# The mask's counters behind the flags, first rows in four pieces, and a first gate and up product in two passes

### Which function is being tuned?

```python
# layer 0: a 64x64 matrix per batch, then a gated FFN (512 -> 1408 -> 512, ternary weights, scales per output)
y = einsum('bct,bcd->bdt', x, L0_cond_weights[itok_B_1_198])
g = (y @ gate_w.T) * gate_s
u = (y @ up_w.T) * up_s
x = x + ((silu(g) * u) @ down_w.T) * down_s
# layer 1: H = x @ W.T plus a rank-16 adapter per batch (8 adapters), then a quantised linear
h = x @ W.T + ((x @ A[idx].T) @ Bm[idx].T) * scalings[idx]
x = x + quantised(h, absmax/127 per token) @ ternary(weight).T + bias
```

### What was edited?

GpSimd's two `iota` move from ahead of its first `partition_all_reduce` to behind the last one of the first chunk, and a further spare reduction follows them. VectorE's `make_mask`, which reads them, moves from behind hidden tile 5 of the first chunk to its end. The load of the first rows (1 MB in one DMA) becomes four DMAs, one for each pair, issued between the mixing weights, and TensorE waits for them pair by pair. The matmuls on zeros go from 20 to 12. The first tile's gate and up products, which ran gate first and then up with high and low part by turns, now run all high parts of both, and then all low parts of both.

```diff
-    WARM = 20
+    WARM = 12
@@ sync
+            def load_first_rows(pair):
+                sp.dma_start(xr[:, pair, :], x_rows[2 * pair:2 * pair + 2].rearrange("b c t -> (b c) t")
+                             ).then_inc(xr_first[pair], 16)
             sp.dma_start(mix_i[:], mix_idx_dram).then_inc(mix_idx_in, 16)
-            load_rows(0)
+            load_first_rows(0)
             sp.wait_ge(mix_idx_in, 16)
             sp.wait_ge(mixw_zero, 1)
-            for j in SP_MIX:
-                load_mix_weight(sp, 0, j)
+            for pair in range(PAIRS):
+                load_mix_weight(sp, 0, SP_MIX[pair])
+                if pair + 1 < PAIRS:
+                    load_first_rows(pair + 1)
@@ tensor
             def first_mix():
-                pe.wait_ge(xr_in, 16)
                 for pair in range(PAIRS):
+                    pe.wait_ge(xr_first[pair], 16)
                     pe.wait_ge(mixw_in[pair], 2 * 16)
...
+            def first_gate_up(exact):
+                for ready, ys, done in ((y_hi_done, ys_hi, False), (y_lo_done, ys_lo, True)):
+                    for k in range(KD):
+                        pe.wait_ge(ready, k + 1)
+                        for which, finished in ((0, gate_done), (1, up_done)):
+                            mm = pe.matmul(bank[which][:], weight(0, which, k)[exact],
+                                           ys[k] if exact else ys[k].bitcast(F32),
+                                           start=(k == 0 and not done), stop=(k == KD - 1 and done))
+                            if k == KD - 1 and done:
+                                mm.then_inc(finished, 1)
...
-                        a, b = gate(i, exact, y_lo_done if i == 0 else None)
-                        up(i, b, exact)
+                        if i == 0:
+                            first_gate_up(exact)
+                        else:
+                            a, b = gate(i, exact)
+                            up(i, b, exact)
@@ vector
-                if i == 5:
-                    make_mask()
...
             y_low(1, mix_psum)
+            make_mask()
@@ gpsimd
-            pool.iota(part_i[:, 0:1], pattern=[[0, 1]], base=0, channel_multiplier=1).then_inc(iota_done, 1)
-            pool.iota(nums_i[:], pattern=[[1, P // RANK]], base=0, channel_multiplier=0).then_inc(iota_done, 1)
             pool.wait_ge(reduce_ready, 1)
             pool.partition_all_reduce(reduce_warm[:], reduce_warm[:], P, RMAX).then_inc(reduce_ready, 1)
             for i in range(TILES):
...
             pool.partition_all_reduce(wsum[:, 1:2], wsum[:, 0:1], P, RADD).then_inc(wsum_all, 1)
+            pool.iota(part_i[:, 0:1], pattern=[[0, 1]], base=0, channel_multiplier=1).then_inc(iota_done, 1)
+            pool.iota(nums_i[:], pattern=[[1, P // RANK]], base=0, channel_multiplier=0).then_inc(iota_done, 1)
+            pool.wait_ge(reduce_ready, 2)
+            pool.partition_all_reduce(reduce_warm[:], reduce_warm[:], P, RMAX).then_inc(reduce_ready, 1)
```

More of the change, by code:

```diff
@@ L162, in adaln_ffn_kernel @@
         raw_in = [sem(f"raw_in{i}") for i in range(TILES)]
+        xr_first = [sem(f"xr_first{pair}") for pair in range(PAIRS)]
         xr_in = sem("xr_in")
@@ L361, in mix @@
             def mix(c):
-                pe.wait_ge(xr_in, (c + 1) * 16)
+                pe.wait_ge(xr_in, c * 16)
                 for pair in range(PAIRS):
@@ L375, in mix, with split_products @@
                     mm.then_inc(mix_done, 1)
-            def split_products(psum, lhs, hi, lo, exact, first, last, ready=None):
+            def split_products(psum, lhs, hi, lo, exact, first, last):
                 n = len(lhs)
                 for k in range(n):
-                    if ready is not None:
-                        pe.wait_ge(ready, k + 1)
                     for part in (hi[k], lo[k]):
@@ L395, in _, with gate @@
             ys_lo = [y_lo[:, k, :] for k in range(KD)]
-            def gate(i, exact, ready=None):
+            def gate(i, exact):
                 a, b = 2 * (i % 2), 2 * (i % 2) + 1
                 split_products(bank[a][:], [weight(i, 0, k) for k in range(KD)], ys_hi, ys_lo, exact,
-                               True, True, ready).then_inc(gate_done, 1)
+                               True, True).then_inc(gate_done, 1)
                 return a, b
+            def first_gate_up(exact):
[8 more added lines that the diff above has]
+                                mm.then_inc(finished, 1)
             def up(i, b, exact):
```

### Where does the old version spend its time?

How to read it: one execution, slowest core, us unless ns; L and a number is a source line. 1 busy time by engine, 2 the same in 40 slices (tenths; PEclk the granted TensorE clock), 3 DMA queues, 4 the chain that set the end, 5 groups by cost and what they waited for, 6 DMA issues and landing times.

```text
span 706.5 us, 8892 instructions
## 1 busy us (share of the span) xinstructions
PE 683.0 (97%) x3237; PEld 559.9 (79%) x3244; DVE 378.6 (54%) x492; ACT 202.2 (29%) x311; POOL 23.1 (3%) x35
## 2 busy tenths in 40 slices
PE   5899999999999999999999999999999999999993
PEld 3688888788887888878888788878888788887793
DVE  3487643845258261763527553483616726185448
ACT  4364322224221241213322142212422124121230
POOL 1110001000010000100001000100001000010010
PEclk9799999999999999999999999999999999999998
DMA  7375100032001220030100310002100200003001
GB/s 248 135 282 175 63 7 0 1 120 67 2 0 45 74 67 0 0 119 3 63 0 0 119 62 5 0 21 98 66 1 0 85 34 2 1 0 120 2 1 60
DMA packets 21419, 37.91 MB, mean 54 GB/s; under 512 B 6642, under 2 KB 7682, under 8 KB 21138
## 3 DMA queue, kind: packets, MB, share of 16 engines
q1 hardware_dynamic: 20834, 36.64, 15.1%
q10 hardware_dynamic: 464, 0.85, 0.4%
q0 software_dynamic: 96, 0.05, 0.1%
HBM read 29.15 MB, written 8.39 MB: 53 GB/s over the span
## 4 chain that ended last, share of the span: by engine, by line
PE 93%; DVE 3%; issue 3%; POOL 1%; ACT 0%; DVEq 0%; POOLq 0%
PE bank L384 46%; PE acc L384 22%; PE bank L423 5%; PE bank L422 5%; PE bank L421 5%; PE bank L348 4%; PE bank L453 3%; DVE per_token L773 1%; DVE per_token L781 1%; DVE h L789 0%; PE bank L594 0%; DVE h L791 0%; DVE xc L926 0%; DVE q L794 0%; PE bank L591 0%
## 5 line engine op out<-in xcount | busy, mean ns | idle before, releaser
L384 PE MATMUL bank<-y_hi,ffn 128*128 128x512 f32 x704 | 277.1, 394 | 8.1 <-POOL flags L953 7.5
L384 PE MATMUL bank<-y_lo,ffn 128*128 128x512 f32 x704 | 275.4, 391 | 0.0
L384 PEld LDWEIGHTS bank<-y_hi,ffn 128*128 128x128 f32 x704 | 133.1, 189 | 37.4 <-issue 9.1
L384 PEld LDWEIGHTS bank<-y_lo,ffn 128*128 128x128 f32 x704 | 133.0, 189 | 27.7
L384 PE MATMUL acc<-hid_hi,ffn 128*128 128x512 f32 x348 | 136.0, 391 | 0.0
L384 PE MATMUL acc<-hid_lo,ffn 128*128 128x512 f32 x348 | 135.4, 389 | 0.0
L732 DVE SCALAR_TENSOR_TENSOR hid<-bank,vecs,gated 128x512 f32<-128x512 f32 x88 | 65.3, 742 | 104.3 <-PE bank L384 104.1
L645 ACT ACTIVATE hid_hi<-hid 128x512 fp32r<-128x512 f32 x88 | 55.6, 632 | 187.1 <-DVE hid L732 184.1
L636 ACT ACTIVATE gated<-bank,vecs 128x512 f32<-128x512 f32 x88 | 60.6, 688 | 140.6 <-PE bank L384 140.5
L738 DVE TENSOR_TENSOR hid_lo<-hid,hid_hi 128x512 fp32r<-128x512 f32 x88 | 60.9, 692 | 65.7 <-ACT hid_hi L645 65.7
L773 DVE TENSOR_REDUCE per_token<-h 128x512 f32<-128x2048 f32 (+2 forms) x10 | 31.0, 3097 | 88.4 <-ACT h L649 88.4
(11 more groups left out here) (121 smaller groups left out, 558.0 us busy)
## 6 DMA issues: line engine op xcount, KB each, us to landing
xr<-x_rows SPq DMA_DIRECT2D x8, 1024.0 KB, 5.2
xc<-x_cols SPq DMA_DIRECT2D x32, 256.0 KB, 3.6
out<-xc SPq DMA_DIRECT2D x28, 256.0 KB, 2.0
xc<-ffn_w SPq DMA_DIRECT2D x4, 768.0 KB, 4.4
w_stage<-ffn_w SPq DMA_DIRECT2D x3, 768.0 KB, 5.8
h<-ffn_w SPq DMA_DIRECT2D x3, 768.0 KB, 4.9
per_token<-qw_t SPq DMA_DIRECT2D x1, 1024.0 KB, 7.4
w_stage<-w_t SPq DMA_DIRECT2D x1, 1024.0 KB, 7.6
```

The source lines that it names most:

```text
L384: mm = pe.matmul(psum, lhs[k][exact], part if exact else part.bitcast(F32), start=first and k == 0 and part is hi[k], stop=last and k == n ...
```

### How long did it take before?

| what | value |
|---|---|
| time, median of 3 | 707.93 us |
| the profiled execution: its own time | 708.69 us |
| the profiled execution: its span | 706.5 us |
| mean granted TensorE clock | 0.989 |
| TensorE (matmul) busy | 683.0 us, 97% of the span |
| VectorE busy | 378.6 us, 54% |
| ScalarE busy | 202.2 us, 29% |
| GpSimd busy | 23.1 us, 3% |
| chain of waits that ended last, by engine | PE 93%, DVE 3%, issue 3%, POOL 1% |
| granted clock in the first four slices of 17.66 us, tenths | 9, 7, 9, 9 |

### What was predicted before the run?

The prediction took GpSimd's late first flag to bound the start: 707.9 - 6.4 (earlier start) - 1.3 (clock) gave some 700.2 us, or 698.9 if the clock stays up. It expected 700.0 us, range 697.0 to 704.0.

### Did it help?

Change in run time: -1.2%.

| | before | after |
|---|---|---|
| median time | 707.76 us (4 runs) | 699.11 us (698.70 to 699.63, 4 runs) |
| the profiled execution: time, span | 708.69, 706.5 us | 698.70, 696.5 us |
| ratio to before | | 0.9879, 95% interval 0.9862 to 0.9896 |

The change takes 8.65 us (1.2%) off, clear of the measurement's noise. Three rows of the page after: the busy time of each engine, then TensorE's busy tenths and the granted clock, in slices of 17.4 us. The first slices were 5 and 8 tenths busy before and are 7 and 9 now, and the 7 in the clock is gone.

What follows compares the result with a forecast made beforehand.

Steps and rivals of the forecast that it cites:

- That GpSimd, not TensorE, bounds the start: Before the first gate product: TensorE stands 7.45 us until the first flag, which GpSimd has late through idling 9.30 and 6.25 us.
- The way in which it might have ended slower: At the start: first gap is GpSimd's start-up, reduction still near 19 us, clock low in the mix; about 709.5 us; slower 0.04.
- That the first reduction would take the iota's place near 12.6 us, and the gate start near 14.1: At the start: reduction near 12.6 instead of 19.06 us, first gate product near 14.1 instead of 20.53; 6.4 us gained.
- The reading of the gaps as code fetched on a turn from one kind of instruction to the other: GpSimd's 9.30 and 6.25 us gaps at the start: code fetched for one kind of instruction, then for the other.
- That the earlier mix is hidden behind the flag: First mix: rows by pairs end it perhaps at 11 us instead of 13.08, making y ready in time, but hidden behind the flag.
- That the two passes have little left to gain: First tile's gate and up products: high parts first let the low parts come later, with little left to gain.
- The clock term: First products after the pause: 12 matmuls took 5.3 us at half clock, 2.7 at full; of 2.6 us about half, 1.3, counted.
- The moved mask and the second pair of gaps at no cost: Moved mask and second pair of code fetches: they lie beside a busy TensorE, with slack; counted as 0.

### Why was the prediction right, and which of its steps missed?

The main cause of the gain is the place of the two iota. Each takes 0.13 us, but GpSimd idled 9.30 us ahead of the first of them and 6.25 us more before it could run a reduction again, and the reduction gives the flag that TensorE must read before the first tile. With the two iota and the mask that reads them moved, a spare reduction behind them, and nothing else, the kernel took 699.74 us, against 707.96 before. With all of the change made but the two iota put back, it took 709.33 us. The whole change takes 699.11.

**That GpSimd, not TensorE, bounds the start** was right: TensorE's idle 7.45 us ahead of the first gate product are gone, and the kernel with the iota put back has them again, as 9.79 us. The way in which it might have ended slower did not come about: the first gap did not stay when the iota was gone, and with 12 matmuls on zeros in place of 20 the granted clock was still 1.00 in the mix.

**That the first reduction would take the iota's place near 12.6 us, and the gate start near 14.1** missed. It was taken that one gap would stay, as the reduction's own. The reduction had no gap at all as the first instruction of its kind (0.17 us, at 3.45 us), so both gaps went with the iota. The gate product started at 12.11 us, 8.4 us earlier than before, not 6.4.

**The reading of the gaps as code fetched on a turn from one kind of instruction to the other** fits, and is not shown. Moved into the first chunk, the same pair costs 7.88 and 6.36 us there, with none of GpSimd's loads outstanding; with the iota put back, the reduction that follows a reduction at that place has no gap; and at each turn the trace has a pair of MODIFY_POOL_CONFIG on GpSimd that the source does not ask for. What passes in the gap is on no record: the DMA record shows no transfer at all in the 6.36 us. The Trainium skill, "GPSIMD Engine Reference", section "Instruction dispatch", says that the first call to a freshly loaded kernel pays a load of about 6 us that no profile instruction shows. This case's traces agree for the reduction (6.25 us before, 6.36 us after), and show more ahead of the iota (7.13 to 9.30 us).

**That the earlier mix is hidden behind the flag** was wrong, since the flag came at 7.3 us and y is what the first tile waits for. The mix ended at 12.1 us instead of 13.1, and the second tile started at 17.39 us, against 18.39 with only the iota, the mask and the spare reduction moved: 1.0 us in the traces, 0.6 us in the medians, which their spread does not separate.

**That the two passes have little left to gain** was right. With the old order put back the kernel took 699.58 us, and the second tile started at 17.36 us, no later than with the two passes.

**The clock term** was mis-sized: half of 2.6 us was counted, and all of it came. The granted clock is 1.00 from the mix on, as TensorE's only pause behind the mix, apart from a few tenths, is now 1.25 us; before it had fallen to 0.50 (1.2 GHz) in the 7.45 us pause and stayed there for 5.3 us of products. Filling that pause with 28 matmuls on zeros, with the flag almost as late as before, let the first 48 products pass in 11.14 us instead of 13.66 and gave 2.5 us back (705.50 us).

**What was not in the sum** is the wait that took its place. The second tile's flag comes from VectorE's test of that tile, which stands behind the low parts of y. Between the gate's start at 12.11 and the end of the third tile at 24.92 lie 12.8 us for 48 products that took 11.1 with the pause filled: 1.7 us lost, 1.25 of them to that flag and 0.4 in the first tile, whose 16 products took 4.0 us instead of 3.63 as y arrives piece by piece. So the terms are: start 8.4 us earlier, clock 2.5 us, minus 1.7 us, together 9.3 us in the traces by the end of the third tile, and 8.65 us in the medians of the whole. The sum of the prediction took 7.7 us off and gave 700.2 us. That it came so close is luck in part: two terms were too small, together by 3.2 us, and a loss of 1.7 us was left out.

**The moved mask and the second pair of gaps at no cost** was right. The mask's operations run from 75.1 to 76.4 us in the trace after, and TensorE has no pause there; GpSimd's gaps end at 67.20 us, and the next reduction that is waited for comes at 111.35.

Two things stay open: what GpSimd does in the gaps, and why the time is 1.4 us above the kernel before, not equal to it, with the iota put back. There the gap ahead of the reduction is 9.11 us instead of 6.25 and lies beside transfers of 244 GB/s instead of 136. That transfers lengthen the gap is possible but wasn't tried.

### What carries over to other kernels?

Look at the idle time ahead of a tiny GpSimd instruction, not at its duration. Two instructions of 0.13 us held the first flag up by two gaps of together 15.5 us, and cost 8 us of the time, because they stood between GpSimd's start and its reductions; order GpSimd's work so that each kind comes in one run, first the kind that gates another engine, and turn to the other where nobody waits. The spare reduction that turns back early is a precaution; what it is worth was not measured. When one wait is taken away, follow the same resource to the next consumer (here the second tile's flag) before counting the whole of it as gain. A long pause on TensorE can cost its own length and a slow stretch behind it: 7.45 us of pause brought 2.5 us more, 1.25 us of pause none.

### What did the runs show of the hardware?

- The turn from memsets or reductions to an iota left GpSimd idle for 7.13 to 9.30 us, and the turn from an iota to a reduction for 5.79 to 6.36 us, once 9.11 us, over the traces of six kernels. A reduction ahead of any iota had a gap of 0.17 to 0.19 us, and one right behind another reduction none. Two records of MODIFY_POOL_CONFIG, which the source does not name, stand on GpSimd at each of these turns and ahead of the first instruction of the two kinds, and nowhere else.
- TensorE's granted clock was still 0.94 on average over 13.1 to 16.0 us, the first 2.9 us of its pause in the kernel before, and 0.50 from 16.0 on. The pause of 1.25 us in the kernel after left it at 1.00.
